# A two-layer transformer block on eight cores: the second expansion of the own forgets moved to ScalarE, and all engines in another explicit order

## The chip, the cores and the metric

One Trainium2 chip, all eight cores, each with its own engines: TensorE (PE), VectorE (DVE), ScalarE (ACT), GpSimd (POOL), and SyncE (SP), which only issues transfers. The batch of 128 sequences is split over the cores, 16 each; the cores exchange nothing. The metric is the device time of the slowest core in microseconds (us), the median of several runs. Everything is float32.

## The reference

The block takes x of 128 sequences of 32 tokens of 128 features, and adds four residual branches in turn:

```python
x = x + attention0(adapter(x, cond))              # 16 heads of 64, rotary, softmax, full attention
x = x + experts0(modulated_linear(x, cond))       # 8 experts + 1 shared, top 2, SiLU-gated, hidden 256
x = x + attention1(modulated_head_mixing(x, cond)) # linear attention whose queries are solved
x = x + experts1(generated_linear(x, cond)) + skip # 8 experts, top 2, hidden 256
```

The part that the change touches is `attention1`. For each of 16 heads of 8 features it runs over the tokens of a sequence:

```python
h_kk = f_t * h_kk + b_t * k_t k_t^T        # f_t = sigmoid(x Wf + delta), per head and token
h_kv = f_t * h_kv + b_t * k_t v_t^T
o_t  = solve(h_kk + diag(lamb), q_t) @ h_kv
```

## The kernel before

A core has 512 tokens: four attention tiles of 128, and from the first expert layer on two chunks of 256 tokens (`CHUNKS`, index c), each of two tiles (n or u). Tokens lie on the partitions in the solves; features do in the expert layers.

**Stages.** (1) Setup and attention 0, per tile t: projections (`a_queries`, `a_keys`, `a_values`), rotation on VectorE and GpSimd (`a_rope`, steps c, s1, s2, a), transposition on TensorE (`a_qkT`) and copies by ScalarE (`a_qT`, `a_kT`), scores, softmax (`a_max`, `a_sub`, `a_exp`, `a_total`, `a_over`, `a_probs`), transposed probabilities (`a_probsT`), product with the values (`a_pv`, L320), output product (`a_y`) and residual (`a_x1`). (2) Expert layer 0, of units of 128 hidden features, 18 for each chunk (units 0 to 35): `unit_up` (two products of 256 columns, L875 and L876), `unit_silu` on ScalarE, `unit_mul` on VectorE (L1931), `unit_down` (four products, L896); after each pair of units `expert_scale` on ScalarE weighs the expert's output and GpSimd's `expert_add` sums it. Three banks form the ring between up and down. Ahead of a chunk's first unit come `f_x1T`, `f_xm`, `f_y`, `f_yT`, and for the weights `f_r0`, `f_logits`, `f_e0`, `f_weights`. (3) The modulated mixing over heads, functions `k_...`. (4) Attention 1, functions `m_...`, per chunk. (5) Its output and the generated linear layer, functions `s_...`. (6) Expert layer 1, units 36 to 51 of chunk 0 and 52 to 67 of chunk 1, of the same kind, with `unit_sum` (TensorE adding through the identity) for part of the experts.

**Attention 1 in detail.** `m_forget_logits` and `m_project_k`, `m_project_v` project; `m_gates`, `m_tanh` and `m_sigmoid` make the forgets and betas `fb`. `m_own_forgets(c, n)` on VectorE (L2149) spreads the 16 forgets of tile n over the 32 columns of the later-steps mask: an own-forgets matrix `fm[:, n]` of 128 x (16 x 32). `m_forgets` on TensorE (L1056) multiplies it by `same_batch`, which brings every token's forget to all tokens of its sequence. `m_span` scans it to decay products (L2209). `m_norms` and a root by Newton steps (`m_norm_step`), fed by `m_squares` and `m_planes` on ScalarE, normalise keys and queries (`m_key` L2186, `m_query`); `m_beta_key`, `m_added` build the per-token updates (L2199); `m_states` (L1080) sums them over time; `m_keep` on ScalarE copies the states to the systems. `m_diagonal` (L2223) opens the elimination (`m_pivot`, `m_column`, `m_products`, `m_differences`) and `m_back`, `m_out_of_above` end it; all on VectorE. Then `m_query_rows`, `m_queries`, `m_key_query` (L1108), `m_decayed` (L2310), `m_outputs` (L1119) and `m_gate` (L2318) form the output, and the `s_` chain (norm, `s_ogT`, `s_x3T` L1144, `s_t`, `s_z`, `s_squares` L2349, `s_rz`, `s_zn`, `s_znT`, `s_r1`) leads to expert layer 1.

**Order.** Nothing plans at run time. Each engine has a list of calls written out by hand, and runs it strictly in that order; semaphores counted by `Steps` tie the lists together. A `Steps` object asserts that its names are counted in a fixed order, so `g_dve` ("fb0 fb fm0 fm1 span0 span1") holds that `m_own_forgets(c, 0)` and `(c, 1)` come before `m_span(c, 0)` on VectorE. The buffer `fm` is shared by both chunks: `m_own_forgets(1, n)` waits until TensorE has read chunk 0's. ScalarE's copies all go through the helper `copy` (L1442), so its groups are told apart by tile and form. ScalarE keeps one set of function tables at a time; a change between the exponential and SiLU is an `ACT_TABLE_LOAD`.

Of the kernel before, what the change touches and what calls it, by code (L numbers as in the profile page):

```python
# [530 lines left out]
H1, D1 = 16, 8  # L531
# [96 lines left out]
def mixing_phase(nc, ctx, dram, ps, w, loaded, loaded_early, late, arena, x1, attention, attend, out):  # L628
# [72 lines left out]
    fb0, fb = (each(arena, [P, 2, SYS]) for _ in range(2))  # L701
# [52 lines left out]
    g_dve = steps("g_dve", "fb0 fb fm0 fm1 span0 span1")  # L754
# [94 lines left out]
    def tensor(pe):  # L849
# [197 lines left out]
        def m_forgets(c, n):  # L1047

            pe.wait_ge(*g_dve[c].done(f"fm{n}"))
# [134 lines left out]
        a_queries(0)  # L1184
        a_down(1)
        a_keys(0)
        a_values(0)
        a_fold(1)
        a_qkT(0, 0)
        a_up(1)  # L1190
        a_queries(1)
        a_qkT(0, 1)
        a_sum(1)
        a_scores(0)
        a_keys(1)
        a_turn(1, 0)
        a_turn(1, 1)
        a_qkT(1, 0)
        gates()
        a_queries(2)  # L1200
        a_qkT(1, 1)
        a_values(1)
        a_keys(2)
        a_scores(1)
        a_pv(0)
        a_qkT(2, 0)
        sums()
        a_qkT(2, 1)
        a_queries(3)
        a_values(2)  # L1210
        a_keys(3)
        a_y(0)
        a_pv(1)
        a_scores(2)
# [7 lines left out]
        a_scores(3)  # L1222
        a_pv(2)
        f_y(0)
        f_r0(0)
        unit_up(0)
        a_y(2)
        unit_up(1)
        unit_up(2)
        a_pv(3)  # L1230
        unit_up(3)
        unit_down(0)
        a_y(3)
        unit_up(4)
        unit_up(5)
        unit_down(1)
        unit_down(2)
        unit_down(3)
        unit_up(6)
        unit_up(7)  # L1240
        unit_up(8)
        unit_down(4)
        unit_down(5)
        unit_down(6)
        unit_up(9)
        unit_up(10)
        unit_up(11)
        unit_down(7)
        f_x1T(1)
        unit_down(8)  # L1250
        unit_down(9)
        f_y(1)
        unit_up(12)
        unit_up(13)
        unit_down(10)
        f_r0(1)
        unit_down(11)
        unit_up(14)
        unit_up(15)
        unit_up(16)  # L1260
        unit_down(12)
        unit_down(13)
        unit_up(17)
        unit_down(14)
        generated_weights()
        unit_down(15)
# [3 lines left out]
        unit_up(19)  # L1270
        unit_up(20)
        k_x2T(0)
        unit_up(21)
        k_kx(0)
        unit_down(18)
        unit_down(19)
        unit_down(20)
        unit_up(22)
        unit_up(23)
        unit_down(21)  # L1280
        unit_up(24)
        unit_up(25)
        unit_down(22)
        unit_down(23)
        unit_up(26)
        unit_up(27)
        unit_down(24)
        unit_down(25)
        unit_up(28)
        unit_up(29)  # L1290
        unit_down(26)
        unit_up(30)
        unit_up(31)
        unit_down(27)
        unit_down(28)
        k_mix(0, 0, 0)
        unit_down(29)
# [3 lines left out]
        unit_up(32)  # L1301
        k_y(0)
        unit_up(33)
        unit_down(30)
        m_forget_logits(0)
        m_project_k(0)
        unit_down(31)
        unit_up(34)
        unit_up(35)
        unit_down(32)  # L1310
        m_project_v(0)
        unit_down(33)
        unit_down(34)
        unit_down(35)
        m_forgets(0, 0)
# [32 lines left out]
        s_x3T(0)  # L1348
        s_t(0)
        s_z(0)  # L1350
        s_znT(0)
# [6 lines left out]
        unit_down(36)  # L1358
        unit_down(37)
        unit_up(40)  # L1360
# [3 lines left out]
        unit_down(39)  # L1364
        unit_up(43)
        unit_sum(18)
# [4 lines left out]
        unit_sum(20)  # L1371
        unit_down(42)
        unit_up(45)
        m_queries(1)
        unit_up(46)
        unit_up(47)
        m_key_query(1)
        unit_down(43)
        m_outputs(1, 0)
        m_outputs(1, 1)  # L1380
        unit_down(44)
        unit_down(45)
        unit_up(48)
        unit_up(49)
        unit_up(50)
        s_early(1)
        unit_down(46)
# [3 lines left out]
        unit_sum(21)  # L1391
        s_t(1)
        unit_sum(22)
        s_z(1)
        unit_down(48)
        unit_down(49)
        unit_up(51)
        unit_sum(23)
        unit_sum(24)
        s_znT(1)  # L1400
        unit_down(50)
        unit_down(51)
        s_r1(1)
        unit_up(52)
        unit_up(53)
        unit_up(54)
        unit_up(55)
# [1508 lines left out]
```

## Time and profile before

| what | value |
|---|---|
| median of 3 runs | 314.08 us (311.88 to 315.5) |
| the profiled execution's own time | 314.52 us |
| its span on the slowest core (6) | 312.9 us |
| busy: PE, DVE, ACT, POOL | 259.2, 195.4, 119.9, 47.9 us |
| chain of work that ended last | PE 64%, DVE 15%, issue 11%, ACT 5% |
| transfers | 13.28 MB, nearly all in the first 45 us |

The profile is one execution, on the slowest core where nothing else is said. Spans are from a core's first to its last instruction; the execution takes 1.6 us more than the longest. "Idle before" in brackets is what an engine waited just ahead of an instruction, with the instruction that released it. PEclk is the granted TensorE clock, 1.00 being 2.4 GHz and 0.50 being 1.2 GHz. In the timeline, neighbouring instructions of one line are merged ("x4").

### The profile page before, as it was taken

What the parts mean: (1) busy time and instruction counts of PE and PEld (TensorE: products, weight loads), DVE (VectorE), ACT (ScalarE), POOL (GpSimd) and SP (SyncE); (2) the same over time, 40 slices, a digit from 0 to 9 for tenths busy, and PEclk for the clock granted to TensorE, in tenths of its full rate; (3) what the DMA queues carried; (4) which work ended last, traced back from release to release, by engine and by line L of the source; (5) the groups of instructions that cost most, each with busy time, mean ns of one, the idle gap of its engine ahead of it and who ended that gap; (6) DMA issues with size and microseconds to landing.
All of it is one profiled execution on the core that took longest, in us unless ns stands there. A gap on an engine that the chain in (4) does not pass through costs nothing.

```text
span 312.9 us, 7543 instructions; the slowest of 8 cores (300.4 to 312.9 us)
## 1 busy us (share of the span) xinstructions
PE 259.2 (83%) x2635; PEld 204.5 (65%) x2635; DVE 195.4 (62%) x475; ACT 119.9 (38%) x281; POOL 47.9 (15%) x64
## 2 busy tenths in 40 slices
PE   3699687998799999999998810777879499999994
PEld 2435445486689897888986700764565387779894
DVE  0238889796463254398647998977646887433431
ACT  2012453326232447369245421005132135535853
POOL 7124351131010211121302000000000100000122
PEclk9999999788668888888888855587566579999999
DMA  6999950000000000400000000000000000000000
GB/s 159 299 351 298 251 185 3 1 2 3 2 0 0 2 0 3 64 0 2 0 2 4 4 0 0 1 2 2 3 4 2 0 1 3 2 0 3 0 18 19
DMA packets 7777, 13.28 MB, mean 42 GB/s; under 512 B 4039, under 2 KB 6637, under 8 KB 6973
## 3 DMA queue, kind: packets, MB, share of 16 engines
q1 hardware_dynamic: 7741, 12.81, 14.0%
q8 instruction: 22, 0.36, 0.5%
q14 instruction: 14, 0.11, 0.1%
HBM read 12.29 MB, written 0.51 MB: 41 GB/s over the span
## 4 chain that ended last, share of the span: by engine, by line
PE 64%; DVE 15%; issue 11%; ACT 5%; POOL 2%; DMA 1%; DVEq 1%; POOLq 0%; ACTq 0%
PE ps L875 9%; PE ps L876 9%; PE ps L896 9%; PE ps L1000 6%; PE ps L263 5%; PE ps L1080 3%; PE ps L329 2%; PE ps L320 2%; PE ps L297 2%; ACT shared L1442 2%; DVE shared L511 1%; PE ps L1023 1%; PE ps L916 1%; DVE shared L436 1%; DVE shared L2264 1%
## 5 line engine op out<-in xcount | busy, mean ns | idle before, releaser
L1931 DVE TENSOR_TENSOR p_hid<-p_sil,ps 128x256 f32<-128x256 f32 x68 | 27.8, 418 | 31.9 <-ACT p_sil L1442 24.4
L1442 ACT ACTIVATE p_sil<-ps 128x256 f32<-128x256 f32 x68 | 25.3, 385 | 32.2 <-PE ps L876 28.1
L1000 PE MATMUL ps<-w_ident,shared 128*128 128x128 f32 x128 | 19.5, 328 | 16.7 <-DVE shared L2120 16.7
L1000 PEld LDWEIGHTS ps<-w_ident,shared 128*128 128x128 f32 x128 | 19.2, 243 | 16.9 <-issue 16.9
L1442 ACT ACTIVATE p_scaled<-ps,p_cw 128x128 f32<-128x128 f32 x68 | 21.2, 365 | 18.0 <-PE ps L896 15.0
L263 PE MATMUL ps<-shared 128*128 128x512 f32 x48 | 26.5, 690 | 1.5 <-ACT shared L359 0.8
L875 PE MATMUL ps<-p_yT,w_w 128*128 128x256 f32 x72 | 25.7, 444 | 0.0
L876 PE MATMUL ps<-p_yT,w_w 128*128 128x256 f32 x72 | 25.5, 442 | 0.0
L896 PEld LDWEIGHTS ps<-w_w,p_hid 128*128 128x128 f32 x144 | 22.5, 223 | 2.6 <-issue 1.2
L896 PE MATMUL ps<-w_w,p_hid 128*128 128x128 f32 x144 | 23.5, 310 | 0.2 <-DVE p_hid L1931 0.2
L875 PE MATMUL ps<-p_xnT,w_w_up 128*128 128x256 f32 x64 | 20.6, 406 | 0.0
L1857 POOL TENSOR_TENSOR p_res<-p_res,p_scaled 128x256 f32<-128x256 f32 x16 | 13.2, 826 | 47.5 <-ACT p_scaled L1442 47.0
L876 PE MATMUL ps<-p_xnT,w_w_up 128*128 128x256 f32 x64 | 20.0, 395 | 0.0
L1869 POOL TENSOR_TENSOR p_rz<-p_ms,p_half 128x2 f32<-128x2 f32 x2 | 1.6, 822 | 112.5 <-DVE p_ms L2354 112.5
L876 PEld LDWEIGHTS ps<-p_yT,w_w 128*128 128x128 f32 x72 | 16.1, 224 | 2.9
L896 PE MATMUL ps<-w_w_dn,p_hid 128*128 128x128 f32 x128 | 18.0, 280 | 0.0
L263 PEld LDWEIGHTS ps<-shared 128*128 128x128 f32 x48 | 9.6, 217 | 12.8 <-issue 12.7
L896 PEld LDWEIGHTS ps<-w_w_dn,p_hid 128*128 128x128 f32 x128 | 16.5, 191 | 2.2 <-issue 1.4
L1442 ACT ACT_TABLE_LOAD x11 | 14.1, 1283 | 8.1 <-DVE shared L2098 4.8
L1442 ACT ACTIVATE shared<-shared 128x256 f32<-128x256 f32 (+3 forms) x25 | 8.5, 377 | 19.6 <-DVE shared L2192 6.2
L875 PEld LDWEIGHTS ps<-p_yT,w_w 128*128 128x128 f32 x72 | 14.2, 222 | 2.2 <-issue 0.9
L1442 ACT ACTIVATE shared<-ps 128x256 f32<-128x256 f32 (+4 forms) x26 | 9.1, 381 | 15.1 <-PE ps L1080 5.2
(247 smaller groups left out, 488.8 us busy)
## 6 DMA issues: line engine op xcount, KB each, us to landing
w_w<-w SPq DMA_DIRECT2D x1, 2304.0 KB
w_w_up<-w_up SPq DMA_DIRECT2D x1, 2048.0 KB
shared<-w_qkv SPq DMA_DIRECT2D x1, 1536.0 KB, 8.6
late<-early_rows SPq DMA_DIRECT2D x1, 1183.0 KB, 11.0
w_w<-w SPq DMA_DIRECT2D x1, 1152.0 KB
w_w_dn<-w_dn SPq DMA_DIRECT2D x1, 1024.0 KB
shared<-w_out SPq DMA_DIRECT2D x1, 512.0 KB, 10.3
shared<-x SPq DMA_DIRECT2D x1, 256.0 KB, 12.0
```

Source lines behind the costliest of these rows:

```text
L263: last = nc.tensor.matmul(bank[:, j * 512:(j + 1) * 512], xnT[:, tile, :], w_qkv[:, part * INNER + j * 512:part * INNER + (j + 1) * 512], ...
L297: last = nc.tensor.transpose(PROJECTED[i][:, p * P:(p + 1) * P], rot[:, i, p * P:(p + 1) * P], ident[:])
L320: last = nc.tensor.matmul(psZ[h % 2 * HD:(h % 2 + 1) * HD, h // 2 * P:(h // 2 + 1) * P], v[:, t % 2, h * HD:(h + 1) * HD], pbd[:, h, :], s ...
L329: last = nc.tensor.matmul(psS[:, 0:P], oT[:, p, :], w_out[:, p, :], start=(p == 0), stop=(p == PAIRS - 1))
L875: nc.tensor.matmul(bank[:, 0:CH], wa, x_in, start=True, stop=True)
L876: nc.tensor.matmul(bank[:, CH:2 * CH], wb, x_in, start=True, stop=True).then_inc(up, 1)
L896: last = nc.tensor.matmul(ps[:, bank, n * P:(n + 1) * P], tile_(hid[:, u % RING, :], n), weights, start=(which == 0 and n == 0), stop=(whi ...
L1000: last = nc.tensor.matmul(tile_(M_BANK[c][0], n), weighted[:, at:at + D], ident[:], start=(o == 0), stop=(o == H1 - 1))
L1080: last = nc.tensor.matmul(state[rows_, h, 0:KK], span[c][rows_, n, head, :], U_[c][rows_, n, :, head], start=True, stop=True)
L1442: return nc.scalar.activation(out_, in_, func, **kw)
L1857: tt(total, before, scaled[:, at % 2, :], ALU.add).then_inc(acc, 1)
L1931: tt(hid[:, u % RING, :], sil[:, u % RING, :], UP_BANK[u % RING][:, CH:2 * CH], ALU.mult).then_inc(mul, 1)
```

## The change

The second own-forgets matrix of each chunk is now written by ScalarE: 16 copies of the mask `own_later` (128x32), each scaled by one head's forget as a per-partition pointer. `fm1` becomes a step of ScalarE's, and `m_forgets(c, 1)` waits for it there. VectorE keeps `m_own_forgets(c, 0)`.

```diff
-    g_dve = steps("g_dve", "fb0 fb fm0 fm1 span0 span1")
+    g_dve = steps("g_dve", "fb0 fb fm0 span0 span1")
+    g_act = steps("g_act", "fm1")
...
         def m_forgets(c, n):
-            pe.wait_ge(*g_dve[c].done(f"fm{n}"))
+            pe.wait_ge(*(g_act if n else g_dve)[c].done(f"fm{n}"))
...
+        def m_own_forgets(c):
+            act.wait_ge(*g_dve[c].done("fb"))
+            if c:
+                act.wait_ge(*m_pe[c - 1].done("fa1"))
+            for h in range(H1):
+                last = copy(fm[:, 1, h, :], own_later[:], scale=fb[c][:, 0, H1 + h:H1 + h + 1])
+            last.then_inc(g_act[c]("fm1"), 1)
```

Besides, the calls of all four engines stand in another order; the work of every call is as before. Of the new order, in the sequence of the stages:

- TensorE, attention: keys and values of tile 0 ahead of its queries, and the keys' rotation first in every tile (VectorE and GpSimd too); `f_y(0)` between `a_scores(3)` and `a_pv(2)`; `a_y(3)` only after `unit_up(15)`.
- GpSimd: the `a_xb` after the first rotations.
- ScalarE, end of attention:

```diff
...
         a_oT(1)
+        key_demodulation_rows()
+        a_exp(2)
         a_kT(3)
-        a_exp(2)
+        a_qT(3)
         a_v(3)
-        key_demodulation()
-        key_demodulation_rows()
-        a_qT(3)
+        a_oT(2)
         a_exp(3)
-        a_oT(2)
-        softplus()
-        f_e0(0)
         unit_silu(0)
         unit_silu(1)
         unit_silu(2)
+        f_e0(0)
+        softplus()
+        unit_silu(3)
```

- VectorE: `softplus_in` behind `f_logits(0)`; `unit_mul(33)` and `(34)` ahead of `m_gates(0)`; `m_span(0, 0)` inside the root steps.
- ScalarE, expert layer 0: `k_exp(0, 1)` right behind `k_exp(0, 0)` and one `expert_scale`; `m_own_forgets(0)` between `unit_silu(35)` and `m_planes(0)`, with `expert_scale(16)`, `(17)` and `m_value(0)` behind it.
- ScalarE, chunk 1: `m_own_forgets(1)` between `m_queries(0)` and `m_planes(1)`; `s_square(0)` ahead of `m_key_rows(1)`.
- VectorE, chunk 1: `m_out_of_above(0, 1)` ahead of `m_own_forgets(1, 0)`; `m_span(1, 0)`, `m_decayed(0, 0)` and `(0, 1)` among the root steps; `m_gate(0)` ahead of `m_added(1, 0)`; `s_squares(0)`, `s_mean_eps(0)` and `s_logits(0)` one or two elimination steps earlier.
- TensorE, chunk 1:

```diff
...
         m_key_query(0)
+        m_forgets(1, 1)
         m_outputs(0, 0)
         m_outputs(0, 1)
-        m_forgets(1, 1)
+        s_early(0)
         m_states(1, 0, 0)
         m_states(1, 0, 1)
         m_states(1, 1, 0)
+        s_ogT(0)
         m_states(1, 1, 1)
-        s_early(0)
-        s_ogT(0)
-        m_keys(1)
-        m_gate_rank(1)
         s_x3T(0)
         s_t(0)
         s_z(0)
+        m_keys(1)
+        m_gate_rank(1)
```

- Expert layers: ups, downs, scales and muls of neighbouring units change places; `unit_up(46)` and `unit_down(43)` stand ahead of `m_queries(1)`, `unit_sum(21)` and `(22)` ahead of `s_early(1)`, `unit_up(52)` ahead of `s_r1(1)`.

## Rows read from the trace of the kernel before

**Rows 1.** The page of core 6, its first line.

```profile
span 312.9 us, 7543 instructions; the slowest of 8 cores (300.4 to 312.9 us)
```

**Rows 2.** The table of cores: span and mean granted TensorE clock.

```profile
core 2: 303.2 us, clock 0.891
...
core 6: 312.9 us, clock 0.826
```

**Rows 3.** Busy by stage, core 2: stretch, length, PE, PEld, DVE, ACT, POOL, PE clock.

```profile
17.00:85.16 68.16, 57.67 (x541) 37.07 (x540) 51.31 (x93) 24.64 (x31) 17.55 (x19) 0.92 0.38 122
85.16:160.00 74.84, 71.03 (x647) 62.86 (x648) 45.71 (x110) 40.77 (x103) 13.62 (x17) 0.98 0.05 8
160.00:205.60 45.60, 22.89 (x531) 19.35 (x529) 41.35 (x99) 10.03 (x30) 1.66 (x2) 0.74 0.01 2
205.60:225.40 19.80, 16.01 (x392) 11.02 (x392) 12.38 (x34) 6.83 (x19) 0.00 (x0) 0.59 0.01 3
...
240.03:256.24 16.21, 15.69 (x75) 12.99 (x75) 13.43 (x51) 7.07 (x19) 0.00 (x0) 0.89 0.01 2
256.24:277.25 21.01, 20.18 (x244) 16.57 (x245) 7.95 (x24) 9.60 (x30) 0.70 (x1) 1.00 0.01 1
```

**Rows 4.** The same of core 6, for its first expert layer.

```profile
85.70:168.00 82.30, 81.98 (x645) 72.62 (x645) 46.55 (x110) 40.45 (x100) 14.27 (x17) 0.80 0.05 7
```

**Rows 5.** Timeline, core 2, end of attention: start, length, engine, line, operation, idle before.

```profile
72.50 0.69 DVE L499 TENSOR_REDUCE p_sm<-shared 128x16 f32<-128x512 f32 x1 [1.76 <-ACT shared L377]
...
79.04 3.68 PE L320 MATMUL ps<-shared 128*64 128x128 f32 x32
...
83.73 0.42 DVE L1996 TENSOR_TENSOR p_yT<-ps,p_demod 128x256 f32<-128x256 f32 x1 [2.87 <-PE ps L970]
...
85.60 0.67 PE L875 MATMUL ps<-p_yT,w_w 128*128 128x256 f32 x2
```

**Rows 6.** ScalarE's groups by form, core 2: table loads (busy us, mean ns).

```profile
L1442 ACT ACT_TABLE_LOAD x11 | 14.1, 1283 | 7.4 <-DVE shared L2098 4.7 <-PE ps L876 2.4
```

**Rows 7.** The forgets on VectorE, and ScalarE's copies (timeline and groups by form).

```profile
204.78 0.69 DVE L2149 TENSOR_TENSOR shared<-shared,w_own_later 128x512 f32<-128x512 f32 x1 [0.17 <-DVE shared L2142]
...
L1442 ACT ACTIVATE p_scaled<-ps,p_cw 128x128 f32<-128x128 f32 x68 | 21.1, 364 | 16.7 <-PE ps L896 13.0 <-DVE p_cw L2383 2.2 <-POOL p_res L1857 0.5
...
L1442 ACT ACTIVATE shared<-ps 128x128 f32<-128x128 f32 x4 | 1.1, 272 | 0.0
...
L344 ACT ACTIVATE p_ugb<-ps 128x32 f32<-128x32 f32 x1 | 0.2, 197 | 0.8 <-PE ps L217 0.8
...
144.19 0.62 ACT L1442 ACTIVATE p_scaled<-ps,p_cw 128x128 f32<-128x128 f32 x2 [1.81 <-PE ps L896]
```

**Rows 8.** Timeline, core 2, ends of the two solves' preparations.

```profile
154.11 0.60 ACT L1442 ACTIVATE shared<-ps 128x512 f32<-128x512 f32 x1 [0.38 <-PE ps L1023]
...
159.97 0.43 DVE L2186 TENSOR_TENSOR shared<-shared 128x256 f32<-128x256 f32 x1 [0.17 <-DVE shared L1952]
...
211.58 0.69 DVE L2310 TENSOR_TENSOR shared<-ps,late 128x512 f32<-128x512 f32 x1 [2.04 <-PE ps L1108]
...
212.42 2.00 PE L1119 MATMUL ps<-p_values,shared 128*32 128x32 f32 x64 [0.76 <-DVE shared L2310]
...
214.75 0.64 ACT L1442 ACTIVATE shared<-shared 128x256 f32<-128x256 f32 x1 [4.47 <-DVE shared L2192]
...
216.99 0.41 DVE L2318 SCALAR_TENSOR_TENSOR shared<-shared,ps 128x256 f32<-128x256 f32 x1
...
225.40 0.59 DVE L2223 TENSOR_TENSOR shared<-shared,p_lam 128x256 f32<-128x256 f32 x1 [3.04 <-ACT shared L1442]
```

**Rows 9.** Timeline, core 2, chain to the second expert layer.

```profile
228.68 1.22 PE L1144 MATMUL ps<-shared,w_wo 128*128 128x256 f32 x2
...
233.04 0.42 DVE L2349 TENSOR_REDUCE p_ms<-shared 128x2 f32<-128x256 f32 x1 [2.09 <-ACT shared L1442]
...
240.03 1.22 PE L875 MATMUL ps<-p_xnT,w_w_up 128*128 128x256 f32 x2
```

More of the change, by code:

```diff
@@ L1244, in tensor @@
         unit_down(6)
+        unit_up(8)
         unit_up(9)
         unit_up(10)
[L1247 removed]
         unit_down(7)
[L1249 removed]
         unit_down(8)
         unit_down(9)
[L1252 removed]
+        unit_up(11)
         unit_up(12)
         unit_up(13)
[L1255 to L1257 removed]
         unit_up(14)
         unit_up(15)
+        a_y(3)
+        unit_down(10)
+        unit_down(11)
+        unit_down(12)
+        f_x1T(1)
+        unit_down(13)
+        unit_down(14)
+        f_y(1)
+        unit_down(15)
         unit_up(16)
[L1261 to L1262 removed]
         unit_up(17)
[L1264 to L1266 removed]
+        f_r0(1)
         unit_up(18)
@@ L1311, in tensor @@
         m_project_v(0)
+        m_forgets(0, 0)
         unit_down(33)
@@ L1729, in scalar @@
         unit_silu(33)
+        unit_silu(34)
+        expert_scale(15)
         m_tanh(0)
         m_squares(0)
-        expert_scale(15)
+        unit_silu(35)
+        m_own_forgets(0)
         m_planes(0)
-        unit_silu(34)
-        unit_silu(35)
-        m_value(0)
         expert_scale(16)
         expert_scale(17)
+        m_value(0)
         m_key_rows(0)
@@ L1755, in scalar @@
         m_squares(1)
-        m_planes(1)
         m_query_rows(0)
         m_queries(0)
+        m_own_forgets(1)
+        m_planes(1)
         m_value(1)
+        s_square(0)
         m_key_rows(1)
-        s_square(0)
         m_keep(1, 0, 0)
@@ L2439, in vector @@
         a_rope(3, 1, "s1")
-        a_x1(0)
         a_rope(3, 1, "s2")
         a_rope(3, 1, "a")
+        a_max(2)
+        a_sub(2)
+        a_rope(3, 0, "c")
         a_rope(3, 0, "s1")
         a_rope(3, 0, "s2")
-        a_max(2)
-        a_sub(2)
         a_rope(3, 0, "a")
         a_total(2)
+        a_x1(1)
         a_over(2)
-        softplus_in()
-        a_x1(1)
+        f_xm(0)
         a_probsT(2)
-        f_xm(0)
+        f_yT(0)
         a_max(3)
         a_sub(3)
-        f_yT(0)
+        f_logits(0)
+        softplus_in()
         a_total(3)
         a_over(3)
-        f_logits(0)
-        a_probsT(3)
-        a_x1(2)
         unit_mul(0)
         unit_mul(1)
+        unit_mul(2)
+        a_probsT(3)
         f_weights(0)
-        softplus_out()
-        unit_mul(2)
         unit_mul(3)
-        a_x1(3)
         unit_mul(4)
@@ L2524, in vector @@
         k_y1(0)
+        generated_weights()
         unit_mul(32)
+        unit_mul(33)
+        unit_mul(34)
         m_gates(0)
@@ L2631, in vector @@
         m_norm_step(1, "a0")
+        m_span(1, 0)
         m_norm_step(1, "c0")
@@ L2634, in vector @@
         m_norm_step(1, "w1")
+        m_decayed(0, 0)
         m_norm_step(1, "a1")
+        m_decayed(0, 1)
         m_norm_step(1, "u1")
-        m_decayed(0, 0)
         m_key(1)
-        m_decayed(0, 1)
-        m_span(1, 0)
         m_beta_key(1)
+        m_gate(0)
         m_added(1, 0)
-        m_added(1, 1)
-        m_gate(0)
-        m_query(1)
         m_span(1, 1)
         s_norm(0)
+        m_added(1, 1)
         s_norm_mean(0)
+        m_query(1)
         s_norm_guess(0)
```

420 lines of the change are left out of this document (208 added, 212 removed).

## The prediction

> **What bounds the kernel now.** I read the table of cores first: the profiled execution is set by core 6, and the cores of the other die are some 10 us shorter at a higher granted clock [rows 1, 2]. Because nothing else differs between the dies, I place every step on core 2, the longest of the quicker die, and then ask whether core 6 would give the same. Next comes the busy table by stage [rows 3]. The reader is to see three regimes. From 17 to 85.16 us (attention) neither TensorE (57.67 of 68.16) nor VectorE (51.31) is full: the two hand work to each other. From 85.16 to 160 (first expert layer) TensorE has 71.03 of 74.84 us. From 160 to 205.6 (the solve of chunk 0) VectorE has 41.35 of 45.6 and TensorE half. From 205.6 to 225.4 neither is full again (16.01 and 12.38 of 19.8), and from 240.03 on TensorE is full once more, 15.69 of 16.21 and 20.18 of 21.01 us. On core 6 the expert layer is denser still, 81.98 of 82.3 us at a mean clock of 0.80 [rows 4]; a gap closed inside that layer is worth nothing there, but an earlier start of it is worth its full length.
>
> So the end moves if (a) the first expert layer starts earlier, (b) VectorE has less to do in the solve of chunk 0, or (c) the second expert layer starts earlier and its second half (unit 52 on), which needs the solve of chunk 1, does too.
>
> **Part 1: the start of the expert layer.** Before, TensorE does the products with the values of tile 2 (a_pv(2), L320) at 79.04 for 3.68 us, at half clock, and only then f_y(0), whose result VectorE awaits for 2.87 us; yT follows, then the router, and unit_up(0) starts at 85.60 [rows 5]. In the new order f_y(0) stands ahead of a_pv(2), so f_xm, f_y and f_yT lie beside the transposes of tile 2 and the product itself. From the end of a_pv(2) (82.7) to unit_up(0) there are 2.9 us; the router's four small matmuls stay (estimate 0.6), 2.3 us go. a_pv(2) itself needs the transposed probabilities of tile 2. On VectorE the wait of 1.76 us for the exponential of tile 2 [rows 5] goes, since a_exp(2) now stands ahead of a_kT(3) on ScalarE, and softplus_in moves behind f_logits(0); against that the keys-first order gives VectorE two new waits: for the up projection of the second half of the adapter (estimate 2 us, as a_fold(1) is no longer hidden by a rotation) and for a_y(1) (1 us). Net I take 0.9 us, bounds -1.5 and +3. Sum of part 1: 2.3 + 0.9 = 3.2 us.
>
> A cost of this order: on ScalarE f_e0(0) and softplus now stand between unit_silu(2) and unit_silu(3), which is one more change to the exponential's table and back, 2 loads of 1.28 us [rows 6] = 2.6 us. (One such pair goes at k_exp(0,0)/k_exp(0,1), now adjacent but for a scaled copy.) Its cover: TensorE still has a_y(2), three downs, two ups, a_pv(3) and another up ahead of unit_up(6), the first that needs unit_mul(3). I cost it at nothing; without the cover it is 2.6 us.
>
> Inside the expert layer downs and ups change places, at equal work; I take 0 (core 6 has no gap to close).
>
> **Part 2: the copies.** m_own_forgets(c, 1) leaves VectorE, where it took 0.69 us per chunk [rows 7]. In chunk 0 VectorE is the bound, with successors behind every operation: 0.6 us gained. On ScalarE it becomes 16 ACTIVATEs 128x32 with a pointer as scale. No row has that form. A 128x32 copy with a plain scale lasts 197 ns; the pointer adds 364 - 272 = 92 ns (128x128 with and without); two 128x128 with pointer take 0.62 us, so the second hides 0.364 - 0.256 = 0.108. Start to start: 0.197 + 0.092 - 0.108 = 0.18 us, 16 of them 2.9 us [rows 7]. Bounds: 0.09 us if the pointer is free (1.4 us), 0.364 us if nothing overlaps and size does not help (5.8 us). I take 2.9. The Trainium skill (ScalarE: Activation LUTs, What ACT_TABLE_LOAD costs) puts an ACTIVATE at 186 ns + 0.833 ns per element, 93 ns more per pointer operand, and 93 ns of overlap, which makes 213 ns here and 3.4 us for sixteen; by that the sum below would be 0.5 us smaller.
>
> Behind the copies in chunk 0 wait m_planes (m_key needs it), two expert scales, m_value and m_key_rows. The squares end at 154.7 [rows 8] and one unit_silu follows; starting near 155.2 the copies end near 158.1, and planes at 158.8, before m_key, which was at 159.97 and comes to 159.4: hidden, with 0.6 us to spare. m_value ends some 2 us before m_states(0,0,0) needs its bank.
>
> In chunk 1 they fall into ScalarE's gap: it did the queries and m_value until 210.3 and then idled 4.47 us [rows 8]; the copies now stand between those two, from 208.5. m_own_forgets(1) ends near 211.4, planes at 212.1. TensorE has m_forgets(1,1) now ahead of m_outputs(0,0), so the outputs (212.42 before [rows 8]) start about 212.5: level. But VectorE uses its 2.04 us wait before m_decayed for m_span(1,0), and m_gate(0) stands ahead of m_added: it starts near 214.6 instead of 216.99 [rows 8].
>
> **Part 3: the second expert layer.** After m_gate(0) TensorE does s_early(0) and three m_states(1), then s_ogT(0), then the fourth. The normalised output of chunk 0 comes about 6.9 us after the gate's end (two m_added, span, query, eight root steps: their old durations), 221.9; transposition and last state end at 224.2; the diagonal of solve 1, at 225.40 after a wait of 3.04 [rows 8], starts at 224.9: 0.5 us won. The chain of s now starts its x3T product at 224.3, not 228.68. By its old lengths s_squares is ready at 228.6, just as VectorE comes to it, so the wait of 2.1 us at 233.04 goes; m_mean_eps follows, and unit_up(36) starts at 235.0 instead of 240.03 [rows 9].
>
> The second half is bound by the solve. Its end gains 0.5 (start) and 1.5 of the 2.1 us wait (s_logits will wait some tenths), less 0.4 for one unit_mul more inside: 1.6 us. Then TensorE is full between m_queries(1) at 256.24 and unit_up(52) at 277.25 [rows 3]; one up and part of the sums now stand ahead of m_queries(1), in the time won: 1.0 us. Sum 2.6 us. The remaining units are as before.
>
> **Sum:** 3.2 + 0.6 + 2.6 = 6.4 us. The profiled execution is 314.5 us (span 312.9 and 1.6 around it), 0.4 above the median of the runs: 308.1 from it, and I say 308.
>
> **Rivals.**
> A. *No head start for the expert layer.* a_pv(2) stays where it was or the table loads reach unit_up(6): part 1 falls away, 311.2. For it: the two new waits on VectorE; against: the 2.9 us behind a_pv(2) are plain in the rows.
> B. *The second expert layer gains nothing.* TensorE starts it early, then waits for muls and the solve, whose end stays: 310.6. For it: VectorE is at 13.43 of 16.21 us in that stretch [rows 3]; against: the wait of 2.1 us is VectorE's own.
> C. *The copies are long.* At 5.8 us m_key(0) is 2 us late and m_forgets(1,1), with outputs, gate and states behind it, 2.9 us: 308.1 + 4.9 = 313. This decides once a copy takes over about 0.25 us.
> D. *Slower: the clock.* The new order begins unit 36 five us earlier, into a stretch where TensorE is paced by VectorE. TensorE had 16.01 of 19.8 us busy between 205.6 and 225.4 and a mean granted clock of 0.59, against 0.89 from 240.03 [rows 3]. Its work to m_queries(1) is about 17 us in 19.6; were all of it at 1.2 GHz it would be about 29 us, 9.8 too long: 317.8. It costs from the third extra microsecond on; it outweighs the gains from the ninth.
>
> **How the numbers follow.** Forecast 0.56; A 0.15; B 0.12; C 0.07; D 0.10. Within 1% (3.1 us, about what a measurement of this kernel can tell) lie C, half of A (311.2 is at the border), 0.04 of B, 0.04 of the forecast and little of D: same 0.24. Faster: 0.52 of the forecast, 0.08 each of A and B, cut from 0.68 to 0.64 for links between the engines that I did not follow. Slower, D and errors of the forecast in part 1's lower bound: 0.12. Range: below, the upper bound of part 1 (2 us more) and the short copies, with as much again for the clock, to 302; above past C to 315, leaving out D. The likeliest case alone spans 304 to 311.
>
> **What would show it.** unit_up(0) near 82 on core 2 (85.60 before) and its wait for L970 gone; 16 ACTIVATEs 128x32 in about 2.9 us twice, no wait on VectorE of 2 us ahead of m_decayed and s_squares; m_gate(0) over 2 us earlier against the back substitution; unit_up(36) 5 us earlier than by a plain shift, unit_up(52) 6 us earlier in all; granted clock of the stretch between them not below 0.8. Wrong if the copies' start to start is above 0.25 us, if the fourth m_states(1) waits for s_ogT(0) beyond 225, or if TensorE's clock is at half where it now is full.

## The result, and the profile after

The changed kernel takes 297.05 us (median of four, 296.69 to 297.31) where the kernel before took 314.46 (four, 311.88 to 315.5): ratio 0.945, interval 0.942 to 0.947. Forecast were 308.0 us, 302 to 315. The time moved by 17.4 us, not by 6.4.

About 10 us of this are not work that went away: in the profiled execution of before four cores were granted a TensorE clock of 0.81 to 0.84 of full speed on average, its four timed executions took about as long, and where no core is so low, before takes 304 to 306 us. On a chip of that kind the changed kernel was measured once more, beside before: 296.23 against 306.31 us, 10.1 us less, ratio 0.969 (0.965 to 0.973). So the change is worth more than the 6.4 us of the forecast at equal clocks too.

The page of after, first line, and two lines of its table of cores (span and mean granted clock of each):

```profile
span 295.1 us, 7573 instructions; the slowest of 8 cores (292.1 to 295.1 us)
```

```profile
core 2: 294.5 us, clock 0.913
...
core 5: 295.1 us, clock 0.895
```

Before, core 6 was at 0.826 and 312.9 us, core 2 at 0.891 and 303.2 [rows 1, 2]. Now all eight lie within 3 us, none below 0.895. Core 2 alone, which was not at 0.81 before either, gained 8.7 us.

Busy time by stage of core 2 after (stretch, length, PE, PEld, DVE, ACT, POOL, PE clock, DMA share, GB/s), with the stretches cut at the same events as in [rows 3], to half a microsecond:

```profile
17.00:80.92 63.92, 54.39 (x544) 34.45 (x545) 49.66 (x90) 23.00 (x29) 19.49 (x19) 1.00 0.41 129
80.92:152.97 72.05, 69.20 (x645) 61.15 (x644) 46.86 (x112) 43.04 (x117) 13.30 (x17) 1.00 0.05 8
152.97:198.15 45.18, 22.72 (x530) 19.25 (x530) 40.37 (x97) 11.72 (x35) 1.45 (x2) 0.74 0.01 2
198.15:219.10 20.95, 17.34 (x402) 11.94 (x402) 11.71 (x35) 10.65 (x39) 0.00 (x0) 0.59 0.01 3
228.82:247.57 18.75, 17.77 (x84) 14.69 (x83) 16.64 (x62) 8.04 (x21) 0.00 (x0) 0.86 0.00 1
247.57:267.69 20.12, 18.51 (x232) 14.91 (x233) 7.11 (x22) 8.78 (x28) 0.70 (x1) 1.00 0.01 2
```

Attention is 4.2 us shorter and at full clock (0.92 before). From unit_up(0) to m_key(0) it takes 72.05 us, where it took 74.37 (85.60 to 159.97 [rows 5, 8]). The solve is as long as it was, to 0.4 us. From there to the diagonal of solve 1 it is 1.15 us **longer**, and ScalarE has 10.65 us of work in it instead of 6.83: these are the copies. From unit_up(36) to m_queries(1) it is 2.5 us longer (18.75, 16.21 before): unit_up(36) came 11.2 us earlier (228.82, 240.03 before [rows 9]), m_queries(1) only 8.7.

The end of the attention phase and the start of unit 0 on TensorE, core 2 after (start, length, engine, line; lines of TensorE and ScalarE are one above those of before, those of VectorE eleven):

```profile
75.86 1.11 PE L310 MATMUL ps<-shared 128*32 128x64 f32 x64 [1.42 <-ACT shared L359]
76.91 0.70 PE L971 MATMUL ps<-p_xm,w_w2c 128*128 128x256 f32 x2
78.56 1.97 PE L320 MATMUL ps<-shared 128*64 128x128 f32 x32 [0.95 <-DVE shared L511]
80.45 0.61 PE L978 MATMUL ps<-w_w_r,p_yT 128*128 128x8 f32 x4
80.92 0.68 PE L876 MATMUL ps<-p_yT,w_w 128*128 128x256 f32 x2
```

f_y (L971) stands ahead of a_pv(2) (L320); a_pv(2) takes 1.97 us and not 3.68 [rows 5], since the clock is full; only the router lies between it and unit_up(0).

The copies, by group and in the timeline, core 2 after:

```profile
L1443 ACT ACTIVATE shared<-w_own_later,shared 128x32 f32<-128x32 f32 x32 | 7.0, 314 | 0.0
```

```profile
148.73 3.49 ACT L1443 ACTIVATE shared<-w_own_later,shared 128x32 f32<-128x32 f32 x16
152.90 1.10 PE L1057 MATMUL ps<-shared,w_same_batch 128*128 128x512 f32 x2 [0.92 <-ACT shared L1443]
...
200.51 3.50 ACT L1443 ACTIVATE shared<-w_own_later,shared 128x32 f32<-128x32 f32 x16
204.69 2.04 PE L1057 MATMUL ps<-shared,w_same_batch 128*128 128x512 f32 x2 [1.29 <-ACT shared L1443]
206.66 1.74 PE L1120 MATMUL ps<-p_values,shared 128*32 128x32 f32 x64
208.59 0.42 DVE L2329 SCALAR_TENSOR_TENSOR shared<-shared,ps 128x256 f32<-128x256 f32 x1 [2.50 <-PE ps L1120]
219.10 0.59 DVE L2234 TENSOR_TENSOR shared<-shared,p_lam 128x256 f32<-128x256 f32 x1 [3.65 <-ACT shared L1443]
```

Sixteen copies take 3.5 us: one is 0.314 us long, and the next begins 0.212 us after it began (3.49 less 0.314, over 15). TensorE waits for them in both chunks, 0.92 and 1.29 us, and the gate on VectorE 2.50 us behind them.

### The profile page after: what moved, and what is told of

It is laid out like the page before. It is cut to its first block, busy times and chain, and to the rows that moved or that the text cites. A ratio compares the mean times of both kernels' runs of the same rounds, so it can differ in the third digit from the quotient of the medians.

```text
span 295.1 us, 7573 instructions; the slowest of 8 cores (292.1 to 295.1 us)
## 1 busy us (share of the span) xinstructions
PE 239.4 (81%) x2635; PEld 189.2 (64%) x2635; DVE 191.8 (65%) x473; ACT 124.7 (42%) x313; POOL 48.8 (17%) x64
## 4 chain that ended last, share of the span: by engine, by line
PE 46%; DVE 25%; issue 16%; ACT 7%; POOL 3%; DVEq 1%; DMA 1%; POOLq 0%; ACTq 0%
PE ps L876 8%; PE ps L877 7%; PE ps L897 7%; ACT shared L1443 3%; PE ps L263 3%; DVE shared L511 2%; PE ps L329 2%; DVE shared L436 2%; PE ps L912 2%; DVE shared L2275 2%; DVE late L2289 2%; PE ps L917 1%; PE ps L320 1%; PE ps L1001 1%; DVE shared L427 1%
## 5 line engine op out<-in xcount | busy, mean ns | idle before, releaser
L1001 PE MATMUL ps<-w_ident,shared 128*128 128x128 f32 x128 | 18.1, 310 | 13.1 <-DVE shared L2131 13.1
L263 PE MATMUL ps<-shared 128*128 128x512 f32 x48 | 24.5, 634 | 3.2 <-ACT shared L359 2.8
L1001 PEld LDWEIGHTS ps<-w_ident,shared 128*128 128x128 f32 x128 | 17.5, 224 | 13.6 <-issue 13.6
L876 PE MATMUL ps<-p_yT,w_w 128*128 128x256 f32 x72 | 22.0, 388 | 0.0
L877 PE MATMUL ps<-p_yT,w_w 128*128 128x256 f32 x72 | 21.4, 379 | 0.0
L897 PEld LDWEIGHTS ps<-w_w,p_hid 128*128 128x128 f32 x144 | 18.8, 191 | 2.2 <-issue 1.5
L897 PE MATMUL ps<-w_w,p_hid 128*128 128x128 f32 x144 | 19.7, 277 | 0.6 <-DVE p_hid L1942 0.5
L1868 POOL TENSOR_TENSOR p_res<-p_res,p_scaled 128x256 f32<-128x256 f32 x16 | 12.1, 757 | 47.8 <-ACT p_scaled L1443 47.3
L397 POOL TENSOR_TENSOR shared<-shared 128x384 f32<-128x384 f32 x8 | 13.2, 1651 | 33.1 <-DVE shared L436 33.1
L263 PEld LDWEIGHTS ps<-shared 128*128 128x128 f32 x48 | 8.4, 195 | 11.1 <-issue 11.0
L877 PEld LDWEIGHTS ps<-p_yT,w_w 128*128 128x128 f32 x72 | 13.7, 190 | 1.9
```

Source lines behind the costliest of these rows:

```text
L263: last = nc.tensor.matmul(bank[:, j * 512:(j + 1) * 512], xnT[:, tile, :], w_qkv[:, part * INNER + j * 512:part * INNER + (j + 1) * 512], ...
L397: nc.gpsimd.tensor_tensor(rot[:, i, POOL_ROPE], rc[:, i, POOL_ROPE], rs[:, i, POOL_ROPE], ALU.add).then_inc(r_pool[i]("a"), 1)
L876: nc.tensor.matmul(bank[:, 0:CH], wa, x_in, start=True, stop=True)
L877: nc.tensor.matmul(bank[:, CH:2 * CH], wb, x_in, start=True, stop=True).then_inc(up, 1)
L897: last = nc.tensor.matmul(ps[:, bank, n * P:(n + 1) * P], tile_(hid[:, u % RING, :], n), weights, start=(which == 0 and n == 0), stop=(whi ...
L1001: last = nc.tensor.matmul(tile_(M_BANK[c][0], n), weighted[:, at:at + D], ident[:], start=(o == 0), stop=(o == H1 - 1))
```

## The experiments

"Copies on VectorE" means before's two products by VectorE per chunk. Each kernel is set against before on its own chip, as before takes 304 to 306 us on three chips (experiments 5 to 8) and 312 to 315 in most executions on the chip of experiments 1 to 4 and in those of the result, whose chip is not on record.

**1. The new attention order alone.** Before, with the new lists of all engines up to unit_up(0):

```diff
-        a_queries(0)
+        a_keys(0)
         a_down(1)
-        a_keys(0)
         a_values(0)
...
         f_x1T(0)
         a_scores(3)
+        f_y(0)
         a_pv(2)
-        f_y(0)
```

> The kernel before with only the attention phase (all engines, up to unit_up(0)) in the new order; the rest and the forgets as before. Two questions. (1) Order: on a core whose clock stays full, unit_up(0) comes some 4.7 us earlier (core 2: 85.60 before, 80.92 after) and the span is 4 to 5 us shorter, 298.5 against 303.2. (2) Clock: in the kernel before one die ran its first expert layer at a granted clock of 0.80, in the kernel after none did. Theory A: what brings that on is the attention phase's own end (TensorE idle and at half clock just ahead of unit_up(0)); then this run has two even dies and takes about 300.5 us. Theory B: it comes from the later stages or from chance; then one die stays near 0.82 and this run takes about 310 us.

Measured: 302.16 us (302.21, 323.81, 301.96, 302.10) beside 314.35 of before; the one execution of before there without a core at 0.81 took 304.32. So the order up to unit 0 is worth 2.2 us at equal clocks (by that one execution), and no core was near 0.81 in three executions of four. In the fourth, 323.81 us, a whole die was at 0.78 to 0.80: the new order does not rule the low clock out.

**2. The old attention order in the changed kernel.** The reverse of that edit, with copies and all later orders as in after.

> The kernel after with only the attention phase put back into the old order. By theory A one die is at 0.80 in its expert layer again, and the run takes about 311 us; by theory B it stays even, with 297 + 4.7 = 302 us. If every part of the gain lay in the later order and the copies, it would stay at 297.

Measured: 312.74 us; five executions of six (311.8 to 313.2) with cores at 0.82 to 0.85, and one without, 299.84. So the 0.81 comes back with the attention order, though everything behind unit 0 is new.

**3. The copies alone, in the old order.**

```diff
-        m_own_forgets(0, 1)        (VectorE)
+        m_own_forgets(0)           (ScalarE, behind m_planes(0))
-        m_own_forgets(1, 1)        (VectorE)
+        m_own_forgets(1)           (ScalarE, behind m_queries(0))
```

> The kernel before in its old order with one part of the change alone: the second own-forgets matrix written by sixteen scaled copies on ScalarE (behind m_planes(0) and behind m_queries(0)). Forecast's terms: VectorE is rid of 0.69 us per chunk, 0.6 us faster in chunk 0; in chunk 1 level. Together -0.6 us, within what can be measured. If the copies hurt in the old order, because m_forgets(0, 1) and what follows waits for them, +1 to +2 us. The clock of the slower die stays as it was.

Measured: 316.58 us (315.44 to 317.69, six, all with cores at 0.82 to 0.84) beside 314.35: 2.2 us slower. The cores that kept their clock say the same: their median span is 302.9 us (24 of them) against 301.2 of before (34), 1.8 us more. In the old order the copies are a cost. Core 2 of this kernel, chunk 0:

```profile
153.15 3.50 ACT L1443 ACTIVATE shared<-w_own_later,shared 128x32 f32<-128x32 f32 x16
...
157.08 0.42 DVE L1942 TENSOR_TENSOR p_hid<-p_sil,ps 128x256 f32<-128x256 f32 x1 [2.97 <-ACT p_sil L1443]
...
157.76 1.39 PE L897 MATMUL ps<-w_w,p_hid 128*128 128x128 f32 x8 [2.30 <-DVE p_hid L1942]
```

Here the copies stand ahead of unit_silu(34) and (35), and TensorE waits 2.30 us for p_hid, which unit_mul makes of their output. In chunk 1 they cost nothing that shows: the outputs start at 212.33 (212.42 before [rows 8]).

**4. The new order without copies.** After's lists; both own-forgets products of a chunk one behind the other on VectorE.

> The kernel after in its new order, but both own-forgets matrices on VectorE (the second right behind the first). If the copies carry a part of the gain, this is 0.7 to 1.4 us slower than 297.05; if the copies cost more than they save (3.5 us each, TensorE waited 0.92 and 1.29 us for them), it is up to 2 us faster. The gain itself is from the order: over 15 of the 17.4 us stay.

Measured: 294.22 us (293.38 to 295.11); later, on another chip (run 16 below), 294.62 beside 303.69 of before, ratio 0.971 (0.967 to 0.975). It is the lowest time of all, but it was never run on one chip with the changed kernel, and set against before on their own chips the two cannot be told apart (0.971, 0.967 to 0.975; 0.969, 0.965 to 0.973). The spans of the single cores speak for it: their mean is 290.9 and 291.6 us without copies (two chips) and 293.5 and 293.4 with them (the result, a third chip), while that of before moves by 1 us from chip to chip (300.5 to 301.5). Core 2, where the same products stand:

```profile
150.73 1.02 PE L1056 MATMUL ps<-shared,w_same_batch 128*128 128x512 f32 x2
...
201.29 2.08 PE L1056 MATMUL ps<-shared,w_same_batch 128*128 128x512 f32 x2
203.29 1.74 PE L1119 MATMUL ps<-p_values,shared 128*32 128x32 f32 x64
205.57 0.42 DVE L2318 SCALAR_TENSOR_TENSOR shared<-shared,ps 128x256 f32<-128x256 f32 x1 [1.52 <-PE ps L1119]
```

Neither forget product waits now. The gate comes at 205.57, 3.0 us earlier than in after; this profile was ahead by 1.1 us before chunk 0's copies already (first forget product at 148.43 against 149.51), so at most 2 us of it are left for the copies.

**5. One chunk at a time** (runs 13, 14, 16, on one chip).

```diff
-        m_own_forgets(0)           (ScalarE)
+        m_own_forgets(0, 1)        (VectorE, behind m_own_forgets(0, 0))
```

> The kernel after with chunk 0's second own-forgets product back on VectorE (one 0.69 us instruction); only chunk 1 has the 16 copies on ScalarE. In the profiles TensorE waits 0.92 us for the copies of chunk 0 and 1.29 us for those of chunk 1, where the kernel without copies waits for neither; after took 297.05, without copies 294.2. Theory A (each wait is paid in full and nothing gives it back): 297.05 - 1.1 = 296 us. Rival B (the solve hides chunk 0's wait and chunk 1's alone counts): 297 us. Rival C (chunk 0's copies are the whole cost, as all behind them is in sequence): 294.5 us.

> The kernel after with chunk 1's product back on VectorE; only chunk 0 has the 16 copies. Theory A: 297.05 - 1.3 - 0.3 = 295.5 us (0.3 us for p_values and the weight products behind it). Rival B: 294.3 us. Rival C: 297 us.

> The new order without copies once more, as the reference for the two one-chunk kernels on this chip: 294.2 us as before, and no core at 0.81, if the clock's part hangs on the old attention order.

Measured: copies in chunk 1 only 295.42 (295.03 without one execution of 298.71), in chunk 0 only 294.92, in none 294.62. That is 0.4 and 0.3 us, less than the waits they cause, and less than the executions of one kernel differ (294.08 to 296.0 without copies): neither chunk's cost is clear of noise, and no theory is decided by it. Together it is 0.7 us; with the 296.23 of the changed kernel on a third chip it would be 1.6, with the first pair (294.22, 297.05) 2.8. So what the copies cost in the new order was measured between 0.7 and 2.8 us, by pairs of which only the first is of one chip. Chunk 0's wait is mostly taken up again behind it: the medians over the cores have its first m_states 1.06 us later than without copies (156.94, 155.88), and unit_up(36) no later.

**6. The order, stage by stage** (copies on VectorE). New order to the end of the first expert layer, then new order up to unit 36.

> The kernel before with the new order of all engines from the start to the end of the first expert layer (chunk 0's gates); the copies stay on VectorE and the solve, chunk 1 and the second expert layer keep the old order. With the new attention order alone the time was 302.2 us. Theory A (the second part of the gain lies in the solve and behind it: diagonal(1), the outputs and unit_up(36)): 300 to 302 us, unit_up(36) within 1 us of where the attention order alone has it less the head start. Rival B (the new order of the first expert layer itself saves the time): 296 to 298 us, with the solve's start some 4 us earlier.

> The kernel before with the new order of all engines from the start up to m_squares(1) and chunk 1 behind the solve, the copies on VectorE, and the old order from unit_up(36) on. With the new order up to the first expert layer the time was 298.1 us, with the new order all through and no copies 294.2 us. Theory A (the last 3.9 us lie in the solve and chunk 1: squares and key rows ahead, unit_up(36) some 4 us earlier; the second expert layer's own order is worth nothing): 294 to 295 us. Rival B (they lie in the second expert layer's order): 297 to 298 us.

Measured: 298.14 beside 304.14 (ratio 0.980, 0.979 to 0.982), and 294.71 beside 304.42 (0.969, 0.966 to 0.973). So at equal clocks: attention 2.2 us, first expert layer 3.8 (6.0 less 2.2), solve and chunk 1 behind it 3.7 (9.7 less 6.0), the second expert layer's own order nothing (294.71 and 294.62), as theory A of the second had it. The last two of these gains set kernels of different chips against each other, and the interval of the last ratio alone is 1.2 us to either side. For the first step my expectation had theory A, no gain in the expert layer; rival B held, with most of its 4 us. Where it comes from, in the busy table of core 4: with only the attention order new (first fence), and with the expert layer's order new too (second):

```profile
80.00:110.00 30.00, 27.68 (x193) 24.90 (x192) 14.84 (x43) 14.83 (x36) 5.39 (x7) 1.00 0.00 1
110.00:140.00 30.00, 26.33 (x178) 22.28 (x177) 21.72 (x43) 19.56 (x52) 6.42 (x8) 1.00 0.12 18
```

```profile
80.00:110.00 30.00, 30.00 (x211) 27.60 (x210) 15.31 (x44) 17.35 (x43) 6.86 (x9) 1.00 0.00 1
110.00:140.00 30.00, 28.23 (x193) 24.26 (x193) 23.51 (x45) 17.97 (x46) 5.69 (x7) 1.00 0.11 18
```

At the same clock and nearly the same start TensorE has 4.2 us more work done by 140 us. What it waited for with the attention order alone, core 4:

```profile
86.81 1.97 PE L320 MATMUL ps<-shared 128*64 128x128 f32 x32 [2.26 <-DVE shared L511]
...
114.13 0.68 PE L896 MATMUL ps<-w_w,p_hid 128*128 128x128 f32 x4 [1.21 <-DVE p_hid L1931]
```

The early start in the old order of the layer runs into a wait of 2.26 us for the transposed probabilities of tile 3, which the layer's new order does not have, and waits for p_hid add up to 3.1 us between 80 and 140 us, where they are 0.5 with it.

**7. The end of the attention phase, and a gap in its middle.** Before as it is, with these edits, singly and together:

```diff
 gap closed, VectorE
-        squared_weights()
         a_rope(2, 1, "s2")
+        a_rope(2, 1, "a")
         a_max(1)
+        a_sub(1)
+        squared_weights()
         styles()
-        a_sub(1)
-        a_rope(2, 1, "a")
 gap closed, TensorE
-        sums()
         a_qkT(2, 1)
         a_queries(3)
+        sums()
```

```diff
 tail, TensorE
+        f_y(0)
         a_pv(2)
-        f_y(0)
 tail, VectorE
-        softplus_in()
         a_x1(1)
+        f_xm(0)
         a_probsT(2)
-        f_xm(0)
+        f_yT(0)
         a_max(3)
         a_sub(3)
-        f_yT(0)
+        f_logits(0)
+        softplus_in()
         a_total(3)
         a_over(3)
-        f_logits(0)
```

```diff
 gap opened, in the changed kernel, VectorE
-        a_rope(2, 1, "a")
         a_max(1)
         a_sub(1)
         a_rope(2, 0, "c")
+        a_rope(2, 1, "a")
```

> The kernel before, with one stretch of the attention phase reordered: on VectorE the rope sum of pair 2's keys goes ahead of a_max(1), a_sub(1), squared_weights() and styles(), and on TensorE sums() goes behind a_queries(3). In the profile of before TensorE stands still for 1.29 and 0.57 us around sums() between 52 and 55 us; its granted clock then reads 0.50 for about 4 us (from 54-56 on) on seven cores of eight, and on four of those seven (cores 4 to 7) it reads 0.81 from 62-64 us to the end. Core 3 has neither. Theory A (this gap, through the half clock behind it, brings on the 0.81): without the gap no core reads 0.50 at 55-60 us nor 0.81 behind it, and the time is that of the even execution of before, 304.3 us, less about 2 us for the 4 us that were run at half clock: 301 to 304. Rival B (the second spell at half clock, at 76-88 us at the end of attention, or the sheer amount of work does it): 0.50 is gone at 55-60 us but the 0.81 is there on some cores, and the time stays at 311 to 314. Rival C (chance): both values turn up, in some mixture.

> As the kernel with the gap closed, and with the end of the attention phase changed too: on TensorE f_y(0) goes ahead of a_pv(2); on VectorE f_xm(0) ahead of a_probsT(2), f_yT(0) ahead of a_max(3), f_logits(0) and softplus_in() ahead of a_total(3). This is step 1 of the prediction alone (2.3 us for f_y and yT no longer queued behind a_pv(2), 0.9 us from an earlier a_pv(2) not included). Theory A (both terms add up): 2 to 3 us less than the kernel with the gap closed, unit_up(0) at 80 to 82 us instead of 83 to 85. Rival B (the expert layer is fed by other work and ends when it did): within 1 us of it.

> The kernel before with the end of the attention phase alone changed: f_y(0) ahead of a_pv(2) on TensorE, f_xm(0), f_yT(0), f_logits(0) and softplus_in() earlier on VectorE; the gap near 52-55 us stays. unit_up(0) should come 2 to 3 us earlier than the 85.60 us of before (2.5 us in the kernel that had the gap closed too). Theory A (the gap brings on the 0.81): 0.81 on some cores as in before. Rival B (the half clock at 76-88 us does): no 0.81. For the end of the kernel: step 1 of the prediction has 2 to 3 us less than before, at equal clocks; the kernel with the gap closed had none of it at its end (305.5 us with and without).

> The kernel after, with one call moved later on VectorE: the rope sum of pair 2's keys, for which TensorE's a_qkT(2, 1) waits, goes behind a_max(1), a_sub(1) and the first product of pair 2's queries, 0.7 + 0.7 + 1.2 = 2.6 us later. TensorE then stands still for 2.6 to 3.5 us near 53 us, where in the profile of after it waits 0.60 us and its granted clock reads 1.00 all along. Theory A (a gap near 52-55 us brings on first 0.50 and some 8 us later 0.81): 0.50 at 56-60 us on most cores, 0.81 on several cores in most executions, and 297 + 3 + 10 = about 310 us. Rival B (the end of the attention phase does it, which stays as it is here): clock 1.00 behind 60 us, and only the gap is paid: 298 to 301 us. Rival C (the gap gives 0.50 but no 0.81): 300 to 302 us.

Measured: gap closed 305.51, gap closed and tail 305.52 (before 304.14 there); tail alone 304.26 (before 304.42; ratio 1.000, 0.998 to 1.001); gap opened in after 298.22. The tail does what step 1 says at its place: with the gap closed unit_up(0) of core 2 starts at 82.43 instead of 84.93, and alone the median core has it at 82.1. Nothing of it reaches the end of the kernel. Experiment 6 makes it likely that the old layer order gives it back, but these traces were not followed to the end for it. Closing the gap took the half clock away at 55 to 59 us, brought it at 65 to 70 on two cores, and the kernel was 1.4 us slower. Core 2 of that kernel:

```profile
55.00:59.00 4.00, 4.00 (x15) 2.08 (x14) 1.99 (x9) 1.62 (x3) 0.00 (x0) 1.00 0.00 0
...
65.00:70.00 5.00, 5.00 (x94) 4.26 (x90) 4.34 (x8) 1.20 (x2) 2.66 (x2) 0.66 0.00 0
```

**8. Does the gap bring on the 0.81?** The gap was chosen because of these rows of before, core 6, then core 2, then core 3:

```profile
52.00:55.00 3.00, 1.14 (x10) 0.86 (x8) 2.75 (x9) 2.06 (x3) 1.00 (x1) 1.00 0.01 3
55.00:59.00 4.00, 4.00 (x12) 2.24 (x13) 2.64 (x11) 2.04 (x2) 0.31 (x1) 0.61 0.00 0
59.00:63.00 4.00, 4.00 (x12) 1.78 (x11) 3.33 (x5) 1.02 (x1) 0.74 (x1) 0.97 0.01 2
63.00:65.00 2.00, 2.00 (x22) 1.87 (x22) 1.97 (x3) 0.00 (x0) 0.00 (x0) 0.95 0.04 8
65.00:70.00 5.00, 4.73 (x103) 4.08 (x100) 4.65 (x9) 1.23 (x2) 2.68 (x2) 0.81 0.00 0
```

```profile
65.00:70.00 5.00, 4.22 (x106) 3.67 (x101) 4.65 (x9) 1.35 (x2) 2.66 (x2) 1.00 0.00 0
```

```profile
55.00:59.00 4.00, 3.76 (x15) 2.27 (x16) 3.01 (x13) 2.18 (x3) 0.04 (x1) 1.00 0.00 0
...
88.00:160.00 72.00, 67.34 (x627) 58.44 (x625) 44.29 (x105) 39.30 (x100) 14.21 (x18) 1.00 0.05 8
```

TensorE has 1.14 us of work between 52 and 55 us on core 6, then works without a break at half clock, comes back to full, and is at 0.81 from 65 us to the end of the expert layer (0.80 there). Core 2 has the spell (0.61) and is back at 1.00 at 65 us; core 3 has neither. In the profiles of experiments 2 and 3 every core at 0.81 also got there at 62 to 65 us, some 4 us behind such a half-clock spell; but many cores with the spell kept 1.00. The kernels with the gap closed and opened were run again beside before on other chips:

> The kernel with the gap near 52-55 us closed, once more. On the chip of its first look before took 304.1 us in all seven executions and no core of any kernel read 0.81, so that the question of the 0.81 was not put; where before is at 312 to 315 us it is. Theory A (the gap and the half clock behind it bring on the 0.81): 304 to 306 us beside a before of 314. Rival B (another stretch of the old attention order does): 312 to 316 us beside a before of 314. If before is at 304 again, the run says nothing of it.

> The kernel after with the gap opened, once more (298.2 us where before took 304.1). Beside a before of 314: theory A gives 0.81 on some cores and about 308 us, rival B no 0.81 and 298 us. If before is at 304, nothing.

> The kernel with the gap near 52-55 us closed, on one more chip. Beside a before of 312 to 315 us: theory A (the gap brings on the 0.81) gives 304 to 306 us, rival B (another stretch of the old attention order does, such as the half clock at 76-88 us, which is still in it) 312 to 316 us. Beside a before of 304 it says nothing of the 0.81.

> The kernel with the gap near 52-55 us closed, beside before on one more chip: with a before of 312 to 315 us, theory A (the gap brings on the 0.81) gives 304 to 306 us, rival B (another stretch of the old attention order does) 312 to 316. With a before of 304 it says nothing of the 0.81 and repeats 305.6.

> The changed kernel itself, unedited, beside before on one more chip. The four single kernels with copies in chunk 0 (294.9), chunk 1 (295.4) or none (294.6) were run on another chip than the 297.05 of after. Theory A (at equal clocks the change is worth 7 us: 304.1 to 297): 296.5 to 297.5 where before takes 304, 297 where it takes 314. Rival B (the 297.05 belongs to its chip; the two chunks' copies add 0.3 and 0.8 us to 294.6): 295.5 to 296.0.

Measured: gap closed 305.58, 305.65 and 306.06 us, gap opened 298.42, the changed kernel 296.23, beside before at 304.42, 303.69, 306.31, 304.42 and 306.31. All these chips were of the other kind, as were those of run 5: before had cores at 0.81 in 1 of 41 executions there, the gap-closed and tail kernels in none of 38. So by the expectation they say nothing of the 0.81, and which stretch brings it on stays open. One execution stands out: with the gap opened in the changed kernel one took 307.5 us with a whole die at 0.85 to 0.86, where the other kernels in the new order had no core below 0.86 in 24 executions on these chips. One of eight is no proof, but the gap is not cleared by it. For the changed kernel neither expectation fits quite: 296.23 lies between 295.5 to 296.0 and 297.

What is shown is the count where the 0.81 is common. Old attention order: 21 executions of 23 (before 10 of 11, four of them by their time of 312 us or more alone, experiment 2 five of 6, experiment 3 six of 6). New attention order: 1 of 12 (after none of 4, experiment 1 one of 4, experiment 4 none of 4). On the chip of experiments 1 to 4 alone it is 17 of 19 against 1 of 8.

## Why the prediction was wrong, by its own steps

**"Nothing else differs between the dies"; the question whether core 6 would give the same: failed, 10 us.** I took core 6's clock of 0.826 [rows 2, 4] as a condition of that core under any order, and asked only whether core 6's time would shift with core 2's. Experiments 1 and 2 show that it hangs on the attention order where it is common; by what mechanism stays open. The rows to see it were at hand: core 6's TensorE was at 0.81 while core 2's was at 1.00, over the same instructions, from 65 us on (experiment 8's rows), 20 us ahead of the stretch of [rows 4]. A rival "the clock comes back on the slow cores" had a price: 312.9 less 303.2, 9.7 us. I had rival D for the clock, but only for a loss and only between unit 36 and m_queries(1); its mean there is 0.86 (0.89 before) and D did not come.

**Part 1, start of the expert layer, 3.2 us: mechanism right, size low.** unit_up(0) came to 80.92 on core 2, 4.7 us earlier. The two terms I had were the unqueued f_y chain (2.3, measured 2.5) and an earlier a_pv(2) (0.9, measured 0.5); the missing one is the half clock under a_pv(2), gone: it took 1.7 us less. The sequence of what stands between (router only) was as forecast. But that a head start "is worth its full length" failed: the attention order alone moved unit 0 by 4.7 us and the end by 2.2, and experiment 7's tail moved unit 0 and not the end.

**"Inside the expert layer downs and ups change places; I take 0": failed, 3.8 us.** The reason given, "core 6 has no gap to close", came from the core at low clock, where TensorE is full just because it is slow. Core 2 had 71.03 of 74.84 us, and once the start is earlier the waits inside grow: between 88 and 160 us it was busy 68.19 us before, and 66.05 with the attention order alone. This is the sum's largest missing term at equal clocks. The extra table loads beside unit 2 and unit 3 (82.24, 84.48 and 87.89 on ScalarE) cost nothing, as costed: on that core TensorE was busy all of the 29.08 us from unit_up(0) to 110 us.

**Part 2, the copies: wrong sign.** Forecast 0.6 us gained in chunk 0 and level in chunk 1; measured 1.8 to 2.2 us lost in the old order, and between 0.7 and 2.8 in the new one. One copy costs 0.212 us from start to start, not 0.18: the overlap was as estimated (0.314 - 0.212 = 0.102, against 0.108) but a lone copy lasts 0.314, where I had 0.197 + 0.092 = 0.289. The estimate from the terms of the Trainium skill (ScalarE: Activation LUTs, What ACT_TABLE_LOAD costs) was 0.213 us; the trace agrees with it, 0.212. Sixteen take 3.5 us, 0.6 more than I had. The rest is place: in chunk 0 they started at 148.73 and held m_forgets(0, 1) for 0.92 us, a user of theirs that my text never set against their end; in chunk 1 m_forgets(1, 1) stands ahead of m_outputs(0, 0), so that its 1.29 us went into outputs, gate and states. Rival C had this path, "once a copy takes over about 0.25 us"; the wait is there at 0.212. The gate came 8.4 us earlier than before, but m_key(0) had come 7.0 us earlier already (159.97, 152.97): 1.4 us are its own, where 2.4 were forecast (216.99 less 214.6).

**Part 3: mechanism right on core 2, but for its first step.** Measured against the shift of 7.0 us at m_key(0), the diagonal of solve 1 came 0.7 us later, where 0.5 earlier was forecast: the copies lie ahead of it, and without them (experiment 4) it came 2.4 us earlier (m_key(0) at 152.85, the diagonal at 215.85). Then s_squares came without its wait of 2.09 us, unit_up(36) 4.2 us earlier than by the shift (forecast 5.0), m_queries(1) 1.7 (1.6) and unit_up(52) 2.6 (2.6; 277.25 to 267.69); the end of core 2 kept 1.7. That only part reaches the end, since the solve bounds the second half, held. The new order of solve and chunk 1 is worth 3.7 us without copies, that of the second expert layer itself nothing, though 1.0 of the 2.6 was put down to it.

**Rivals.** A (no head start) and B (the second layer gains nothing) did not come. The sum of 6.4 against before at equal clocks (304.3, one execution) would have been 297.9, 0.9 above the measured 297.05; side by side on one chip the gain was 10.1 us and not 6.4. By experiments 1 and 6 attention was 1.0 less than its 3.2 at the end, the layer 3.8 more than its 0, solve and behind 1.1 more than its 2.6, and the copies 1.3 to 3.4 less than their 0.6 gained: errors of both signs. Where the sum comes near a measured time it is luck, no proof of its terms.

## What to carry to other kernels

When cores of one program differ in granted clock over the same instructions, price the case in which the low ones come back, and the one in which the others fall, before pricing any edit; and read waits for a term like "no gap to close" on a core at full clock. An early start of a full stage need not reach the end (here 2.2 of 4.7 us) until the order inside the stage can use it. A bundle of many small ScalarE instructions in place of one wide VectorE one (16 in 3.5 us for 0.69) must be followed to its first user on every engine: here the lowest times are those of the new order without them, 294.2 to 294.6 us.

## What the runs showed of the hardware

- The granted clock of one program differs from core to core in one execution: of before's eight cores seven fell to 0.50 (1.2 GHz) at 55 to 59 us and one did not, and four of the seven were at 0.81 later. 0.81 is neither of the two levels (1.2 and 2.4 GHz); it began at 62 to 65 us and lasted through the expert layer. It can be on two cores of a die alone: in the profile of experiment 3 on cores 4 and 5, with cores 6 and 7 at 0.98 or more from 88 to 160 us.
- Chips differ in this: the same kernel took 304.1 us in all seven executions on one, and 314 to 315 in six of seven on another.
- Half-clock spells differ from core to core, and with them the start of the next stage: in before unit_up(0) lies between 82.3 us (core 1, clock 1.00 from 76 to 82 us) and 86.1 (core 6, 0.70; core 2, at 0.53, 85.6), in after between 79.5 and 80.9, with all at 1.00.
- An ACTIVATE of 128x32 with a pointer as scale is 0.314 us long, and the next begins 0.212 us after it began.
